# Moving the splitting of the expert weights behind GpSimd's bias addition, and reordering the first cross-attention steps

### What does this kernel compute?

```python
# self-attention
theta_q = Q * inv_w + phase_bias;  theta_k = K * inv_w + phase_bias
sim = cos(theta_q) @ cos(theta_k).T + sin(theta_q) @ sin(theta_k).T
x = x + (softmax(sim / sqrt(128)) @ V) @ Wo.T + bo
# cross-attention and its perceptron, on layernorm(x)
out = softmax(q @ k.T / 4) @ v          # 16 heads, 1601 keys
x = x + relu(out @ W1 + b1) @ W2 + b2
# experts, on layernorm(x)
idx = argmax(x @ Wr + br); gate = softmax(...)[idx]
x = x + gate * (gelu(x @ W1[idx] + b1[idx]) @ W2[idx] + b2[idx])
```

### What does the change do?

Two tables of `work_order()` and one of `chores()` are changed. No instruction is added or removed on any engine; POOL's and SP's sequences stay as they are.

```diff
-    late = [k for k in range(126, 200) if k % MT not in (0, 1, 2, 3)]
+    late = [k for k in range(139, 204) if k % MT not in (0, 1, 2, 3)]
...
-    for items, at in ((tail(1)[1:], (1, 2, 5, 6, 8, 9)), (tail(2), (61, 70, 71, 76, 77, 79, 80)), (tail(3), (121, 124, 125, 130, 131, 134, 135))):
+    for items, at in ((tail(1)[1:], (5, 7, 10, 11, 13, 14)), (tail(2), (61, 70, 71, 76, 77, 79, 80)), (tail(3), (121, 124, 125, 130, 131, 134, 135))):
...
-    for s, first, last in ((2, 3, 60), (3, 62, 120)):
+    for s, first, last in ((2, 0, 60), (3, 62, 120)):
```

### What does the profiler show before the change?

How to read it: one execution, slowest core, us unless ns; L and a number is a source line. 1 busy time by engine, 2 the same in 40 slices (tenths; PEclk the granted TensorE clock), 3 DMA queues, 4 the chain that set the end, 5 groups by cost and what they waited for, 6 DMA issues and landing times. The chain is left out here.

```text
span 869.0 us, 13959 instructions
## 1 busy us (share of the span) xinstructions
PE 793.6 (91%) x4985; PEld 367.4 (42%) x5012; DVE 434.2 (50%) x926; ACT 563.4 (65%) x817; POOL 162.2 (19%) x157
## 2 busy tenths in 40 slices
PE   4999998899999999999996999999999739999994
PEld 2555543222222222222221223232327629999994
DVE  6936785433342644433275424325131676777764
ACT  1888322789898888889885988979773014334332
POOL 0233920000000101110114101110000021434432
PEclk9999999999999999999997999999997659999998
DMA  9000125854212122720202752230606951111220
GB/s 259 19 0 1 76 39 91 243 111 132 74 55 92 50 73 74 186 80 3 98 1 97 211 177 98 98 121 25 242 1 220 419 217 36 59 58 52 60 61 21
DMA packets 37466, 87.53 MB, mean 101 GB/s; under 512 B 5148, under 2 KB 20640, under 8 KB 36256
## 3 DMA queue, kind: packets, MB, share of 16 engines
q0 software_dynamic: 12912, 46.02, 16.4%
q1 hardware_dynamic: 23360, 40.15, 15.9%
q10 hardware_dynamic: 1136, 0.60, 0.3%
HBM read 62.49 MB, written 24.91 MB: 101 GB/s over the span
## 5 line engine op out<-in xcount | busy, mean ns | idle before, releaser
L1266 ACT ACTIVATE arena<-psum 128x1024 f32<-128x1024 f32 (+1 forms) x416 | 392.3, 1041 | 54.3 <-PE psum L883 54.2
L897 PE MATMUL psum<-arena,vbuf 128*17 128x512 f32 (+1 forms) x1664 | 220.8, 602 | 12.0 <-DVE w1e L1630 9.7
L883 PE MATMUL psum<-w1e,arena 64*128 64x512 f16 (+1 forms) x832 | 131.3, 385 | 5.3 <-DMA w1e<-q_parts 2.4
L1340 ACT ACTIVATE pbuf<-psum,duo 128x128 f32<-128x128 f32 x176 | 47.8, 382 | 89.5 <-PE psum L1072 89.5
L883 PEld LDWEIGHTS psum<-w1e,arena 64*128 64x128 f16 (+1 forms) x832 | 29.4, 95 | 147.4 <-ACT arena L1266 95.0
L735 PE MATMUL psum<-w1e 128*128 128x512 f16 (+1 forms) x358 | 89.5, 380 | 2.4 <-POOL w1e L547 0.8
L1072 PE MATMUL psum<-vbuf,duo 128*128 128x128 f32 x704 | 84.1, 279 | 0.0
L1072 PEld LDWEIGHTS psum<-vbuf,duo 128*128 128x128 f32 x704 | 82.2, 195 | 0.5 <-issue 0.2
L897 PEld LDWEIGHTS psum<-arena,vbuf 128*17 128x17 f32 (+1 forms) x1664 | 27.9, 95 | 91.1 <-issue 81.0
L735 PEld LDWEIGHTS psum<-w1e 128*128 128x128 f16 (+1 forms) x384 | 34.7, 98 | 66.4 <-issue 24.2
L761 PE MATMUL psum<-pbuf,w1e 128*128 128x512 f32 x128 | 61.8, 605 | 0.0
(11 more groups left out here) (260 smaller groups left out, 877.4 us busy)
## 6 DMA issues: line engine op xcount, KB each, us to landing
duo<-in_w POOLq DMA_DIRECT2D x32, 512.0 KB, 4.5
w1e<-in_w POOLq DMA_DIRECT2D x16, 512.0 KB, 6.3
w_parts<-w1e POOLq DMA_DIRECT2D x16, 512.0 KB, 3.2
w1e<-in_w SPq DMA_DIRECT2D x2, 4096.0 KB, 15.0
arena<-w_parts SPq DMA_DIRECT2D x8, 1024.0 KB, 19.8
w1e<-q_parts SPq DMA_DIRECT2D x32, 128.0 KB, 6.5
arena<-k_parts SPq DMA_DIRECT2D x32, 100.1 KB, 9.1
res<-in_x SPq DMA_DIRECT2D x4, 512.0 KB, 12.8
```

The lines of the kernel that those rows point to most:

```text
L883: mm = pe.matmul(bank(2 * (i % 3) + e, QC, n), kst[half, HP * g + hf, t * P:t * P + n], qst[c % 2][half, HP * g + hf, :], start=True, stop ...
L897: mm = pe.matmul(psum[32 * h:32 * h + VW, O_CROSS, :], vx[0:n, t, hh * VW:(hh + 1) * VW], p_x[(2 * k + h // 2) % 6][0:n, (h % 2) * QC:(h % ...
L1266: act.activation(p_x[i % 6][0:n, :], psum[0:n, 2 * (i % 3):2 * (i % 3) + 2, :].rearrange("p b n -> p (b n)"), ACT.Exp, scale=SCORE).then_i ...
L1340: ins = act.activation(hT[j][:, f, :], psum[:, 2 * j + f // 4, (f % 4) * P:(f % 4) * P + P], ACT.Gelu, bias=b1b[j][:, f:f + 1])
```

### What were the times without the change?

| | us |
|---|---|
| median of 3 runs | 869.32 |
| lowest and highest | 869.11, 871.38 |
| the profiled execution | 870.87 |
| its span, first to last instruction | 869.0 |
| PE, ACT, DVE, POOL busy in the span | 793.6, 563.4, 434.2, 162.2 |

### What happened to the run time?

Faster: a run takes 1.3% less time than it did.

The changed kernel takes **859.13 us** (median of 4 runs, 858.91 to 860.62) where the kernel before took 869.57 beside it (4 runs, 869.11 to 871.38). The ratio is 0.987, with a 95% interval of 0.9856 to 0.9885: faster by 10.4 us. The forecast was 857.3, the range 855.0 to 861.3.

A forecast was written before the change was run, and what follows sets the result against it. PE, busy 91% of the span, was taken as the bound, stopped by waits for DVE, itself held by POOL. From the 869.32 us median, 9.9 for the pieces and 2.1 for the first steps gave 857.3 us, range 855.0 to 861.3.

The forecast's parts named there:

- Rival (E): At step 131's copy: DVE is still late for another reason with the pieces gone, no gain; chance 0.01.
- The pieces: Moving DVE's pieces from steps 126 and 129 frees the copy PE waited 8.56 us for: 9.9 us gained by step 134.
- rival (A): POOL's bias addition holds the copy after all: this part gains 3.0 us, total 5.1, 864.2 us; chance 0.06.
- line 605 is still 9.4 us: Sign to look for in the changed kernel's timeline: POOL's bias addition keeps its length of 9.4 us.
- The first steps: First cross scores to `ss` 4 at step 15: 5.1 us removed, 3.0 added, net gain 2.1 us, ends 0 and 3.5.
- The wait at `turn`: Step 10: PE waits 2.2 us for the bank of `sv` 1, which DVE reads behind the layer norm.
- (a): Step 0: `sv` (1.98 us) before PE's second score half leaves ACT one half, about 0.8 us lost once.
- rival (B): The clock falls at step 10: the 2.2 us wait costs a further 1.5 us, 858.8 us; chance 0.10.
- Rival (C): First steps gain nothing, as an unseen wait replaces those removed, DVE's layer norm meeting step 14's copy: 859.4 us; chance 0.08.
- The tail: Last piece ends near 638.0, so load w1(0) lands at 656.5, hidden by 1.9 us before the row store: cost nothing.
- Rival (D): Load w1(0) lands past 658.4 and moves the whole end by the excess; 16 us late gives 871 us; chance 0.03.
- the seven items: Items moved by one step, between steps with more PE than ACT work: cost 0, 0.5 us either way.

The follow-up runs named there:

- e4: Kernel before, pieces at their old steps, but POOL starts its bias addition only after DVE has split the first two pieces: 863.49 us, ratio 0.9913.
- e6: Changed kernel with the one-input scaling of the first two pieces put back at steps 126 and 129: 869.4 us, ratio 0.9965.
- e1: Kernel before with only the 16 pieces moved, from step 139 on: 860.84 us, ratio 0.9882.
- e10: Kernel before with only the 16 pieces moved, e1 measured again: 860.59 us, ratio 0.9883.
- e2: Kernel before with only the first steps and unit 2's items changed, pieces left at step 126 on: 870.68 us, ratio 0.9997.
- e11: The changed kernel unaltered, measured a third time beside the pieces alone: 857.73 us, ratio 0.9848.
- e7: Changed kernel with the last (sixteenth) piece at step 207 instead of 201: 861.64 us, ratio 0.9888.
- the three repeats: The changed kernel unaltered, measured again three times: 857.93, 859.12 and 857.73 us, ratios 0.9841, 0.9865 and 0.9848 against the kernel before.

### Why was the prediction right, and where it wasn't?

**What bounds the kernel, and why the copy was late: right.** PE waited for DVE and DVE for POOL. e4 took the addition away from the piece and the piece was short; e6 put a held operation back before the copy and the wait of 6 us came back. Rival (E) is out.

**The pieces: right, 9.9 us forecast, 10.1 in the trace, 10.1 and 10.0 by the medians of e1 and e10.** The copy ran beside the addition at its own length, as rows 7 and 8 had it, which takes rival (A) out. The other half of this term is what the stalled values did to the clock: over 453.7 to 472.0 us it is 1.00 now. One size was off: `ct`'s line 1486 was costed as held for about a microsecond and took 0.30 us, where it takes 0.175 in the mean of the kernel before. It was held, but only for its last tenth of a microsecond: in this trace and in eight further ones it took 0.29 to 0.36 us and ended 0.03 or 0.04 us after the addition. `q` did not wait for it, since DVE had read the bank at 464.65 and PE was busy until 465.15. So the 0.45 us that the 9.9 counts for the lock were not paid; in their place PE's scores of the next step, whose second half waited 0.48 us for ACT, ended 0.3 us later than worked out. That the two small errors nearly cancel is luck, and what lies on the other side of the margin is e4's wait of 3.47 us.

The sign "line 605 is still 9.4 us" did not come: the addition took 8.94 us. In the kernel before, DVE was in the middle of a scaling when the addition began at 453.66:

```profile
453.49 0.74 DVE L1581 TENSOR_SCALAR w1e<-w1e,w_scale 128x1024 f16<-128x1024 f32 x1
```

The addition took 9.32 to 9.36 us in the three traces that have such a scaling 0.16 or 0.17 us ahead of it (before, e2, e6) and 8.89 to 9.00 us in the ten others. So it seems that whichever came second was held, GpSimd too, here by some 0.4 us; no run tests this by itself.

**The first steps: the waits right, the clock not.** The wait at `turn` was forecast at 2.2 and came as 2.17. At full clock the whole term was right to a few hundredths (39.15 us against 39.17). The step that failed in the traced run is (a), "about 0.8 us lost once" at step 0: it took `sv` at 1.98 us, from a row further on at full clock, while this `sv` now follows directly on the wait for DMA and ran at half clock in six of seven traces, 1.0 to 1.6 us more. And rival (B), the fall at `turn`, was given 0.10 and happened in five of seven traces, at 0.9 to 1.6 us. The argument against it, that the wait of 2.25 us at 154 had another of 2.44 just before it, did not hold: one wait of 2.17 us was enough in five traces, and not in the other two. (a) and (B) together are the 2.6 us between the forecast term and the measured one: against e11, 1.27 us more from the first scores to the first values (5.34 and 4.07) and 1.32 more from `turn` to `q` (7.30 and 5.98). Rival (C), no gain, has the right size for the traced run, but from another cause: DVE's layer norm met nothing. Over all runs the term is 1.7 us, side by side 2.9, and without the pieces nothing measurable (e2), all of it inside the 0 to 3.5 that had been given as its ends. That range is right; the 2.1 itself is neither shown nor ruled out.

**The tail: nothing, as costed.** The load left 16.8 us ahead of the row stores (about 17 forecast). e7 shows that the cover was used: 10 us later costs 3.3 us of waiting. Rival (D) had the right mechanism and a price three times too high.

**The sum.** In the trace: 10.1 gained at the copy, 0.5 lost in the first steps, 1.1 lost before the first cross scores (151.12 to 152.18, ahead of every changed instruction), 1.8 gained in the tail: together 10.3, and the spans differ by 10.2. The last two of these have nothing to do with the change. What lies between the first steps and the copy, the seven items among it, is 262.6 us before and 262.7 after, and from `q` of step 134 to line 920, with the tight place at step 181, it is 179.65 and 179.67: nothing, as costed. The median lies 1.8 us over the forecast; the 2.6 us of fallen clock would be enough for that, but which share of it the runs without a trace had isn't known, and the three repeats, which gained 12.6 to 13.1 us, lie on the other side of the forecast 12.0. A slip without weight: the ends 855.3 and 859.5 of the forecast's own range are 855.4 and 859.4 by its own terms.

### What carries over to other kernels?

Ahead of a long elementwise operation of GpSimd, look at every DVE operation that would run beside it: those with two float32 inputs in SBUF, and fast scalings from SBUF, stood still to its end here, even one of 16 columns, while a copy out of PSUM passed. In a timeline this shows as one DVE instruction of many times its usual length and not as a wait, so look for it in durations, and when one is moved away ask which of its kind comes next. When PE instructions are moved directly behind a wait, cost them at half clock as well, and where a wait of some 2 us is left over, try other PE work in front of it: here that kept the clock full in both traces, though the gain in time (0.6 and 1.6 us) was not clear of the scatter.

### What did the runs show of the hardware that was not expected?

- An operation of 128x16 elements that takes 0.18 us was held for 4.27 us (e4), and a one-input scaling of 0.75 us for 9.375 us (e6).
- The granted clock differs between executions of the same program at the same place after the same wait: behind a wait of 2.16 or 2.17 us it was 0.50 to 0.58 in five traces and 1.00 in two (181.0 to 183.5 us). The same seven traces have first steps of 39.15 to 42.16 us. One traced execution can thus be 2.6 us from its forecast in a term whose instructions and waits inside the stretch are as worked out.
- The work behind the loop, which the change does not touch, took from 211.6 to 217.6 us over the traces, a wider spread than the first steps' whole gain. Its first stretch, from line 920 to line 1061, took 53.8 to 54.0 us where the granted clock was 0.72 (two traces), 54.8 to 55.2 at 0.69 (five) and 57.9 to 58.1 at 0.65 (five); in e7, with its longer wait, 58.4 at 0.68.
